# Channel products woven between the row/column products of a strip

## The diff under test

The channel products of strip n + 2 are issued within the loop over the ranges of the row/column products of strip n, not after it. In batches 0 to 2, channel range 0 comes behind row/column range 3, and channel ranges 1 to 4 behind range 4; in the last batch, channel range j comes behind row/column range j. The first strip of batch 0, whose row/column products are issued elsewhere, keeps its order, and so do the last two strips of each batch.

```diff
+BEHIND = ((), (), (), (0,), (1, 2, 3, 4))
...
                             for r in ((), (0,), (1,), (2,), (3, 4))[j]:
                                 for k in range(2):
                                     channels(b + 1, k, r)
-                    if n + 2 < STRIPS:
-                        for j in range(RANGES):
-                            channels(b, n + 2, j)
-
+                        if n + 2 < STRIPS:
+
+                            for r in (j,) if b + 1 == B else BEHIND[j]:
+                                channels(b, n + 2, r)
```

## What the kernel has to compute

```python
def _L0_conv_ref(x, h):
    h0 = h[::-1]; h1 = sign * h
    out = x
    for axis in range(1, x.ndim):
        s, w = jnp.split(out, 2, axis=axis)
        out = _recon_axis(s, w, h0, h1, axis)   # upsample by 2, correlate with h0 and h1, add
    return out
x = x + _L0_conv_ref(_gn(x), L0_conv_h)
```

## The kernel as it stood

| what | value |
|---|---|
| time, median of 3 runs | 431.64 us (429.81 to 434.86) |
| profiled execution: its own time | 433.5 us |
| profiled execution: span | 432.0 us (cores: 421.1 to 432.0) |
| TensorE busy (PE) | 361.1 us, 84% |
| VectorE busy (DVE) | 243.8 us, 56% |
| ScalarE busy (ACT) | 196.0 us, 45% |
| bytes moved | 120.71 MB, mean 279 GB/s |
| chain that ended last | PE 64%, issue 9%, DMA 8%, ACT 7% |

### Its profile

One profiled execution on the slowest core, in us unless ns is written; L12 is line 12 of the kernel. 1 busy time (PEld: TensorE's weight loads), 2 busy tenths in 40 slices (PEclk: granted clock), 3 DMA queues, 4 the chain that ended last, 5 costly groups with the idle time before them and its releaser, 6 DMA issues.

```text
span 432.0 us, 14930 instructions; the slowest of 8 cores (421.1 to 432.0 us)
## 1 busy us (share of the span) xinstructions
PE 361.1 (84%) x6200; PEld 346.1 (80%) x6200; DVE 243.8 (56%) x531; ACT 196.0 (45%) x376; POOL 20.4 (5%) x42
## 2 busy tenths in 40 slices
PE   0000887999899989999999988899999988999996
PEld 0000787999788989898899987899999988999995
DVE  2698647896456517695656519695555422333333
ACT  0010065144444595334446694244447684444471
POOL 0000300000000000000000000000000000000000
PEclk9999999899999999999999999999999999999999
DMA  7999999969999989999999989999996665555325
GB/s 202 328 338 333 317 333 330 331 223 323 287 273 298 266 301 255 327 298 344 312 341 324 348 317 275 323 304 366 332 319 226 198 205 208 222 209 198 149 101 196
DMA packets 17058, 120.71 MB, mean 279 GB/s; under 512 B 2400, under 2 KB 2912, under 8 KB 5344
## 3 DMA queue, kind: packets, MB, share of 16 engines
q1 hardware_dynamic: 12528, 87.25, 65.6%
q0 software_dynamic: 4464, 32.51, 19.0%
HBM read 86.20 MB, written 33.55 MB: 277 GB/s over the span
## 4 chain that ended last, share of the span: by engine, by line
PE 64%; issue 9%; DMA 8%; ACT 7%; SPq 7%; DVE 2%; POOL 1%; ACTq 0%; DVEq 0%; POOLq 0%
PE ps_hw L393 46%; PE ps_c L370 17%; ACT z L456 7%; DMA x_ring<-x 4%; DMA masks_sb<-masks 4%; SPq L268 3%; SPq L270 2%; DVE records L503 1%; DVE resid L632 1%; PE ps_stat L334 0%; SPq L275 0%; SPq L276 0%; PE ps_stat L349 0%; POOL taps_sb L308 0%; SPq L261 0%
## 5 line engine op out<-in xcount | busy, mean ns | idle before, releaser
L456 ACT ACTIVATE z<-ps_c 64x448 f32<-64x448 f32 (+1 forms) x310 | 157.1, 507 | 170.4 <-PE ps_c L370 165.7
L393 PE MATMUL ps_hw<-m_hw,z 128*64 128x112 f32 (+1 forms) x3296 | 225.4, 265 | 8.4 <-issue 8.2
L393 PEld LDWEIGHTS ps_hw<-m_hw,z 128*64 128x64 f32 (+1 forms) x3296 | 214.1, 151 | 14.2 <-issue 10.1
L632 DVE TENSOR_TENSOR resid<-ps_hw,resid 128x496 f32<-128x496 f32 (+2 forms) x160 | 98.9, 618 | 143.1 <-PE ps_hw L393 141.7
L370 PE MATMUL ps_c<-mc_full,x_ring 115*64 115x96 f32 x2816 | 134.8, 247 | 15.2 <-issue 7.5
L370 PEld LDWEIGHTS ps_c<-mc_full,x_ring 115*64 115x64 f32 x2816 | 123.9, 137 | 22.7 <-issue 21.1
L503 DVE BATCH_NORM_STATS2 records<-x_ring 128x6 f32<-128x512 f32 (+1 forms) x192 | 114.1, 636 | 23.8 <-DMA x_ring<-x 23.6
L326 POOL DMA_DIRECT2D out<-resid x31 | 16.7, 538 | 355.1 <-DVE resid L636 355.1
L334 PE MATMUL ps_stat<-shares,ones 128*128 128x18 f32 (+1 forms) x16 | 3.4, 293 | 30.8 <-DVE shares L543 30.8
L334 PEld LDWEIGHTS ps_stat<-shares,ones 128*128 128x128 f32 x16 | 2.6, 203 | 31.6 <-issue 30.9
L401 PE MATMUL ps_hw<-ones 128*128 128x128 f32 x64 | 9.5, 318 | 11.0 <-DVE records L503 11.0
(11 more groups left out here) (28 smaller groups left out, 24.2 us busy)
## 6 DMA issues: line engine op xcount, KB each, us to landing
x_ring<-x SPq DMA_DIRECT2D x24, 1408.0 KB, 12.8
resid<-resid_in SPq DMA_DIRECT2D x32, 1024.0 KB, 14.8
out<-resid POOLq DMA_DIRECT2D x31, 1024.0 KB, 10.7
x_extra<-extra SPq DMA_DIRECT2D x4, 1504.0 KB, 20.7
x_ring<-x SPq DMA_DIRECT2D x8, 640.0 KB, 20.2
x_ring<-x SPq DMA_DIRECT2D x6, 768.0 KB, 19.5
x_ring<-x SPq DMA_DIRECT2D x2, 512.0 KB, 21.3
out<-resid SPq DMA_DIRECT2D x1, 608.0 KB, 3.4
```

The costliest lines, as they stand in the source:

```text
L393: mm = nc.tensor.matmul(ps_hw[g % BANKS_HW][at:at + step, i * OWN:i * OWN + N1], z[:, FIRST[j] + i, at:at + step], m_hw[:, (n + 1) % 2, :] ...
L456: ins = nc.scalar.activation(to[:, :, q, :], src[q * 64:q * 64 + 64, 0:n * CO].rearrange("p (n c) -> p n c", c=CO), ACT.Copy)
L632: ins = nc.vector.tensor_tensor(r, src[:, 0:size], r, ALU.add)
```

## Forecast, written ahead of the run

TensorE was taken to bound the kernel where the change acts, waiting for little but ScalarE and issue. 431.6 us less 1.4 (last batch) and 2.0 (batches 0 to 2) gave 428.2 us, range 423.8 to 432.4.

## On the chip

Run time went down by 1.2%.

| what | before | after |
|---|---|---|
| median, 16 runs each (us) | 431.25 (429.11 to 434.86) | 426.13 (423.22 to 429.45) |
| ratio of after to before, 95% interval | | 0.9877 (0.9846 to 0.9908) |
| profiled execution: own time / span (us) | 433.5 / 432.0 | 427.3 / 425.8 |
| TensorE / VectorE / ScalarE busy (us) | 361.1 / 243.8 / 196.0 | 362.2 / 244.2 / 195.9 |

The account below looks back on a forecast made before the run.

Parts of the forecast that it names:

- the bank: In each strip's channel products, the last range waits for the copy of range 1 with three banks, costing 0.23 us a strip.
- Within 1%: Whole kernel: measured time less than 1% from the time before, chance 0.60.
- the two terms: Whole kernel: gains of 1.4 us in the last batch and 2.0 us in batches 0 to 2.
- the last batch's term: Last batch: no bank wait left in 6 strips, a gain of 1.4 us.
- the middle batches: Batches 0 to 2: 17 rewoven strips could give up to 3.9 us; 2 us counted because of loads and statistics.
- head start: Batches 0 to 2: channel range 0 ahead of row/column range 4 gives ScalarE some 1.1 us, ending the 0.23 us wait.
- the 1.2 us wait: At one batch boundary: the statistics chain already ends last by 1.2 us, so a faster TensorE meets its next matrix.
- issue stalls: In some strips an issue stall replaces the bank wait (1.02 us in the rows shown); expected to stay in total.
- the seams: Where the two kinds of products alternate: 0.2 us lost at each of 8 in six last strips, 2 in 17 others.
- The slower case: Whole kernel: broken matmul stream loses 16 us, 4 come back, about 444 us; slower by over 1% had chance 0.11.

## Afterwards

### Why the prediction came out as it did

**The main cause.** The time came from a wait that went. With three PSUM banks for channel products, TensorE issued a strip's five channel ranges faster than ScalarE copied them out (88 records in 3.6 us where nothing holds them up, against ten copies in 5.2 us), and stood still until a bank was free. The weave gives ScalarE time. This is shown, not only argued: with the old order kept and a fourth channel bank in place of a fourth bank for the sums, a strip of the last batch fell from 10.35 to 9.77 us, the same as 9.78 us with the weave. With the last batch alone woven the kernel gained 3.2 us of the 5.1; the rest came from batches 0 to 2, whose undisturbed strips fell from 11.32 to 11.03 us.

**Right: the bank, the direction, the time.** 428.2 us was forecast, 423.8 to 432.4 as the range; 426.13 us was measured. "Within 1%" was named as the likeliest case, at 0.60, and the ratio of 0.9877 (0.9846 to 0.9908) lies somewhat beyond it, on the faster side, which had 0.29. A gain of 3.4 us was forecast and 5.1 came; one of the two terms it was added up from was less than half of what was measured, and the other came out near for reasons that hold in part, as told below.

**Wrong: the size of the last batch's term.** The prediction took the 0.23 us that the trace showed as idle for what the wait cost, and counted 6 x 0.23 = 1.4 us. With the last batch alone woven the kernel gained 3.2 us, ratio 0.9926 (0.9893 to 0.9959), close to 6 x 0.57 = 3.4 us. The row is right and the reading was short: a matmul record is drawn 0.25 us long, but back to back records start 41 ns apart on average. A stop is drawn as idle only from the drawn end of the last record. In the kernel before, the first record of the last range starts 0.48 us after the record ahead of it, where 0.04 would do, so 0.44 us are lost there. The first record of the range before it starts 0.15 us after the one ahead, and no idle is shown there at all: this range waited too, for the copy of the first. The two stops are nearly all of the 0.57 us. The check that would have found it was in the rows: 72 records in 383.56 - 380.03 = 3.53 us is 49 ns each, and the 16 behind them took 384.24 - 383.56 = 0.68 us, 42 ns each.

The Trainium skill, "Perfetto Trace Analysis", section "Summary: the profiler window per engine type", says that a matmul's reported window begins with its prefetch and ends at an estimate. The trace agrees as far as it goes: drawn lengths of 0.25 us overlap at a pitch of 41 ns.

**Near in size, and partly by luck: the middle batches.** 2.0 us of a possible 3.9 were counted, since the loads were close behind and the statistics chain was said to end last at one batch boundary, by 1.2 us. Possible were 17 x 0.29 = 4.9 us, by the starts of undisturbed strips (11.32 us before, 11.03 after); with these batches alone woven the kernel gained 1.8 us, ratio 0.9959 (0.9936 to 0.9981), and the mean of its eight cores 3.1. Two steps of the prediction do not hold here. One channel range put ahead of the last row/column range was to give ScalarE a head start with which the wait would go. About half of it stayed, without any idle time drawn: such a strip takes 11.03 us, and 10.73 with a fourth channel bank. And the 1.2 us wait was misread: it stands ahead of the first channel product of the kernel, not at a boundary between batches, as the kernel before shows:

```profile
53.24 0.43 PE L349 MATMUL ps_stat<-mc_scaled,mean_mat 128*128 128x96 f32 x2 [1.22 <-DVE mc_scaled L603]
```

That VectorE waits for a load, its addition comes late and TensorE waits for the bank is seen in the trace (4.49 us of VectorE, 0.53 us of TensorE in one place of the slowest core). With residual loads and stores halved, the weave brought 7.1 us in place of 5.1, which points to the bytes. Nor was all the loss in the middle batches: the first strip of the last batch took 11.6 us in the whole change as a mean of eight cores, behind stops on issue, and 9.78 on every core with the halved loads and stores. That it is the loads alone stays open: the two differences are not far enough apart for their scatter, and issue stalls shrink with the bytes too.

**Right: issue stalls.** They were expected to stay in total: 9.2 us before, 9.0 after, mean of eight cores, or some 10 after if the stops that the profile puts down to ScalarE in the first strip of the last batch are counted as such.

**Did not happen: the seams.** The slower case let each new seam between the two kinds of products cost 0.2 us, for about 444 us. In the woven last batch 28 row/column records take 1.34 us from their start to that of what follows, and 20 channel records 0.83 us: 48 and 41 ns a record, the pitches of long runs too. A seam costs nothing that can be seen.

### What to carry to other kernels

Size a wait of TensorE by the pitch of the starts of its records, inside and outside the stop, not by the idle time shown; here the cost in the last batch was two and a half times the idle row, and a stop of some 0.25 us showed no idle at all. When two engines share a few buffers and one stage makes the faster of them run ahead, putting other work of the fast engine between its bursts does what another buffer would do, without taking the buffer from someone else. A buffer that is taken from someone else was paid for twice here: with the fourth channel bank taken from the sums, TensorE stood 7 us longer for VectorE as a mean of eight cores, and its granted clock averaged 0.982 in place of 0.996. And where a second limit is near, price each stage for itself: woven alone, the last batch gave 3.2 us of a possible 3.4, and the batches during which the next one was being loaded about a third of a possible 4.9 on the slowest core, two thirds on an average one.

### What had not been expected of the hardware

Issue stalls of TensorE shrank with the bytes that the data queues moved: a mean of 9.2 us a core in the kernel before, 4.6 us with its residual loads and stores halved (89.8 MB in place of 120.7), from one profiled execution each, perhaps of different chips. In the woven order the fall is smaller, from 9.0 to 6.1 us. The instruction queue moved the same 50 packets and 0.82 MB in all of them.

More of the bank wait was to be had in the middle batches than its idle row told: with four channel banks an undisturbed middle strip took 10.73 us, 0.59 us less than in the kernel before, although only one wait of 0.23 us was shown in it; the weave of the middle batches, with its one range put forward, got 0.29 us of this.

Where TensorE had stood for a few microseconds, its granted clock fell in several places, so that the wait cost more than itself. With four channel banks and three for the sums it stood 3.46 us up to 88.46 us; the granted clock was 0.50 (1.2 GHz) from 86.3 to 93.1 us, and 24 row/column records took 2.26 us in place of 1.15.
